# Attention scores made in four column strips of the matmul array, in a one-core transformer block

## The diff under test

Each score product of 128 keys is made as four products of 32 keys each. The four have the same moving operand (the queries), a quarter of the weights each, and write partitions 0 to 31, 32 to 63, 64 to 95 and 96 to 127 of the same PSUM columns. The mask products are split in the same way, each taking 32 columns of the identity. Only the last product of a chunk raises `scored`, as before. Value products, transposes, ACT, DVE and the loads stay as they are.

```diff
@@ -946,13 +946,16 @@
                         part = min(width - done, C - at % C)
-                        out = ps_s[:, c % 2, at:at + part]
                         masked = edge and done == 0
                         q = q_at + h * C + first + done
-                        ins = nc.tensor.matmul(out, k_rows[:, k_at + h * S + kb * P:k_at + h * S + (kb + 1) * P],
-                                               q_rows[:, q:q + part], start=True, stop=not masked)
+                        k = k_at + h * S + kb * P
+                        for b in range(0, P, CT):
+                            ins = nc.tensor.matmul(ps_s[b:b + CT, c % 2, at:at + part], k_rows[:, k + b:k + b + CT],
+                                                   q_rows[:, q:q + part], start=True, stop=not masked)
                         if masked:
-                            ins = nc.tensor.matmul(out[:, 0:P], ident_bf[:], mask[:], start=False, stop=True)
+                            for b in range(0, P, CT):
+                                ins = nc.tensor.matmul(ps_s[b:b + CT, c % 2, at:at + P], ident_bf[:, b:b + CT],
+                                                       mask[:], start=False, stop=True)
```

## The computation

```python
q = (x @ Wq + bq).reshape(b, s, H, HD).transpose(0, 2, 1, 3)   # H = 16, HD = 16, s = 4096
mask = cols <= rows + WINDOW                                   # WINDOW = 128
scores = jnp.einsum('bhqd,bhkd->bhqk', q, k) / jnp.sqrt(jnp.float32(HD))
scores = jnp.where(mask[None, None], scores, -jnp.inf)
attn = jax.nn.softmax(scores, axis=-1)
out = jnp.einsum('bhqk,bhkd->bhqd', attn, v)
```

## Baseline

| | us |
|---|---|
| median of 2 runs (2160.57 and 2161.64) | 2161.11 |
| the profiled execution | 2161.43 |
| its span, first to last instruction | 2159.7 |
| attention: first score product to last exponential | 220.8 to 1375.1 |
| PE busy in the whole span | 1945.6 (90%) |
| ACT busy in the whole span | 1349.6 (62%) |

### Its profile

How to read it: one execution, slowest core, us unless ns; L and a number is a source line. 1 busy time by engine, 2 the same in 40 slices (tenths; PEclk the granted TensorE clock), 3 DMA queues, 4 the chain that set the end, 5 groups by cost and what they waited for, 6 DMA issues and landing times. The chain is left out here.

```text
span 2159.7 us, 33152 instructions
## 1 busy us (share of the span) xinstructions
PE 1945.6 (90%) x11417; PEld 870.4 (40%) x11418; DVE 457.2 (21%) x1360; ACT 1349.6 (62%) x1633; POOL 206.6 (10%) x175
## 2 busy tenths in 40 slices
PE   4863999999999999999999999766299999999995
PEld 3532322223222223222232222255266677667764
DVE  4655000000000000000000000145333333333332
ACT  2432789998989988999988999532133333333331
POOL 1000000000000000000000000146312211221121
PEclk9985999999999999999999999876599999999998
DMA  4336310000300004000000000385422212221223
GB/s 137 124 129 121 70 38 8 9 9 16 76 16 9 8 9 84 9 8 9 8 23 16 8 9 1 116 293 192 146 41 34 34 32 33 33 34 32 34 32 95
DMA packets 83767, 115.15 MB, mean 53 GB/s; under 512 B 9372, under 2 KB 75612, under 8 KB 83036
## 3 DMA queue, kind: packets, MB, share of 16 engines
q1 hardware_dynamic: 66616, 90.97, 14.9%
q0 software_dynamic: 13296, 17.80, 4.8%
q10 hardware_dynamic: 3760, 5.03, 0.8%
HBM read 73.03 MB, written 40.74 MB: 53 GB/s over the span
## 5 line engine op out<-in xcount | busy, mean ns | idle before, releaser
L1034 ACT ACTIVATE at_probs<-at_scores 128x1536 f32<-128x1536 f32 (+2 forms) x756 | 1044.8, 1433 | 113.9 <-PE at_scores L955 55.8
L952 PE MATMUL at_scores<-at_q_rows,kept_k_rows 99*128 99x512 bf16 (+3 forms) x2480 | 613.6, 362 | 10.7 <-DMA at_q_rows<-q_parts 9.4
L969 PE MATMUL at_out<-at_probs,kept_v 128*17 128x512 f32 (+3 forms) x4832 | 593.1, 567 | 0.3 <-ACT at_probs L1034 0.3
L952 PEld LDWEIGHTS at_scores<-at_q_rows,kept_k_rows 99*128 99x128 bf16 x2480 | 193.6, 98 | 621.6 <-ACT at_probs L1034 429.6
L1741 ACT ACTIVATE ex_hT<-ex_ps_hT,kept_b 128x128 f32<-128x128 f32 x568 | 154.5, 383 | 375.1 <-PE ex_ps_hT L1698 375.1
L1706 PE MATMUL ex_ps_y<-kept_w,ex_hT 128*128 x1136 | 258.7, 381 | 2.5 <-ACT ex_hT L1741 2.5
L1687 PE MATMUL ex_ps_h<-kept_w,ex_xT 128*128 x568 | 259.9, 601 | 0.9 <-DVE ex_xT L1756 0.9
L1047 DVE COPY at_out_T<-at_out 128x512 f32<-128x512 f32 x32 | 22.1, 692 | 1047.7 <-PE at_out L969 1047.7
L1706 PEld LDWEIGHTS ex_ps_y<-kept_w,ex_hT 128*128 128x128 f32 x1136 | 211.4, 191 | 28.9 <-issue 2.7
L969 PEld LDWEIGHTS at_out<-at_probs,kept_v 128*17 128x17 f32 x4832 | 82.5, 95 | 218.1 <-issue 207.8
L1666 POOL DMA_INDIRECT sums<-ex_y,ex_answer_to x71 | 110.8, 1560 | 485.8 <-DVE ex_y L1798 485.8
(11 more groups left out here) (209 smaller groups left out, 990.4 us busy)
## 6 DMA issues: line engine op xcount, KB each, us to landing
kept_w<-in_W SPq DMA_DIRECT2D x16, 1024.0 KB, 10.2
ex_x_tile<-queue SPq DMA_DIRECT2D x72, 129.5 KB, 2.0
k_parts<-kparts SPq DMA_DIRECT2D x8, 768.0 KB, 3.7
q_parts<-qparts SPq DMA_DIRECT2D x8, 768.0 KB, 3.7
at_q_rows<-q_parts SPq DMA_DIRECT2D x32, 192.0 KB
kept_k_rows<-k_parts SPq DMA_DIRECT2D x4, 1120.0 KB
x_rows<-in_x SPq DMA_DIRECT2D x4, 1024.0 KB, 14.1
kept_k_rows<-k_parts SPq DMA_DIRECT2D x8, 512.0 KB
```

The costliest lines, as they stand in the source:

```text
L952: ins = nc.tensor.matmul(out, k_rows[:, k_at + h * S + kb * P:k_at + h * S + (kb + 1) * P], q_rows[:, q:q + part], start=True, stop=not ma ...
L969: ins = nc.tensor.matmul(ps_o[h * CT:h * CT + HD + 1, first:C], v[:, kb, g * GH + h, :], probs[:, slot, column:column + width], start=i == ...
L1034: nc.scalar.activation(probs[:, c % RING, 0:width], ps_s[:, c % 2, 0:width], ACT.Exp).then_inc(exped, 1)
```

## Measured

Run time went down by 2.5%.

The changed kernel takes 2107.64 us (median of 2104.93 and 2110.34) against 2161.11: a ratio of 0.9752, 95% interval 0.9727 to 0.9778. It is faster by 2.5%. The forecast was 2089 us. Some three quarters of the forecast gain came (53 of 72 us); the mechanism was the one forecast, and one loss was not foreseen at all.

The account below looks back on a forecast made before the run. PE was taken to set the pace in steady attention, ACT close behind. 171 cycles gaining 0.42 us give 72 us, the rest 0: 2161.4 - 72 = 2089 us; own range 2055 to 2118, widened to 2175 over rivals.

Parts of the forecast that it names:

- Gaps removed: Between whole-array scores and value products in strips: gaps of 0.095 and 0.12 us vanish, 120 us; transposes gain gaps, +4 us.
- Products added and weight loads: Score and mask products: four strips cost 0.215 us as one whole product does; their weight loads cost zero.
- What is late next: Steady cycles of four chunks: ACT with two score buffers becomes the bound, 5.45 us instead of 5.87, gain 72 us.
- The size of the sum: Whole kernel: 171 cycles gain 72 us, everything outside the cycles nets 0, giving 2089 us.
- narrow pieces: 672 mask and score pieces of 128 columns: eight instructions need 0.1 us, costing 27 us at most, 6 taken.
- The signs: Marks of being right in attention: it lasts near 1082 us, and the exponentials' idle time falls from 111 to about 40.
- Issue: PE's added instructions: 12 ns each, 320 at a pair's start take 3.8 of 5.55 us, so covered.
- Rival 2: Start of a pair: issue too slow, 36 ns per instruction, +190 us less 72, time 2280; chance 0.06.
- loads that don't hide: Rival at the 2976 groups of four: each shows one weight load of 0.1 us, time 2331; chance 0.06.
- strips at half speed: Rival in score strips: bfloat16 streams at half speed, cycle 7.74 us, time about 2500; chance 0.04.
- no effect: Rival at the gaps: they come from switching destination or shape and stay, time 2161; chance 0.02.
- Rival 4: Score groups cost about 0.015 us more, PE's cycle 5.34, narrow pieces their full 27 us, time 2127; chance 0.12.

Follow-up runs that it names:

- masks whole: The changed kernel with each mask product whole again (128 columns of weights), between score products in strips: 2217.75 us, 1.0254.
- halves: The changed kernel with score and mask products split into two of 64 keys instead of four of 32: 2177.00 us, 1.0063.
- keys late: The changed kernel with the next group's keys loaded in the iteration of tile 5 instead of tile 3: 2097.64 us, 0.9699.
- less work for ACT: The changed kernel with late key loads and, from the 13th chunk on, exponentials over at most 1024 of 1536 columns: 2042.82 us, 0.9452.

## Looking back

### Why the prediction was right, and where it was off

*Gaps removed.* Right, in place and price. Both gaps are gone in the changed kernel and return with the other widths that were tried (masks whole, halves). With ACT out of the way PE's cycle is 5.18 us instead of 5.86: 0.68 for six gaps, 0.11 each. That bfloat16 against 32-bit data is not the cause, which the earlier trace rows had told, was borne out by masks whole. The transposes got the gap that the prediction charged them with: in the changed kernel they start 0.33 us after the last scores (530.89 to 531.22).

*Products added and weight loads.* Right. A group of four takes 0.215 us and its loads hide. By the rule on row groups that the Trainium skill gives in "TensorE: Matmul & The Clock Gate", Part 3 (The mechanism), each group would have shown its load; here four strips with the same rows follow each other after 0.65 / 3 = 0.216 us with loads of 96 ns (9920 of them, which run four beside each other). The measurement decides against it for column strips.

*What is late next.* Right: ACT took over as the bound, with 5.47 us per cycle against the 5.45 worked out, and the two cycles in turn, 5.41 and 5.54, are those of the two score buffers (5.42 and 5.485 in the prediction). The cycle before was 5.86, not 5.87, so a cycle gained 0.39 instead of 0.42.

*The size of the sum.* Too large. 72 us were 171 cycles x 0.42. The rest of attention gained 917.0 - 863.5 = 53.5 us with keys late, as much as 137 full cycles of 0.39. I had counted all 512 full steps into steady cycles, but the first steps of each of the 32 pairs run inside the pair's start: 160 of the 756 chunks lie there, and the other 596 would be 149 cycles. The starts were put at 0 and gained 235.4 - 224.6 = 10.8, since the narrow pieces cost nothing. This PE timeline of the changed kernel shows them at the 0.06 us of the earlier trace rows, where the prediction had 0.1 for eight instructions:

```profile
303.36 0.24 PE L957 MATMUL at_scores<-kept_mask_kq,kept_ident_bf 128*32 128x128 bf16 x4
303.42 0.24 PE L953 MATMUL at_scores<-at_q_rows,kept_k_rows 99*32 99x128 bf16 x4
303.48 0.24 PE L957 MATMUL at_scores<-kept_mask_kq,kept_ident_bf 128*32 128x128 bf16 x4
```

Together 64 us against 72: without the stops the forecast would have been 8 us off. The signs were too hopeful in the same way. Attention lasts 1105 us, and 1090 with keys late, not 1082. ACT's idle time was to fall to 40 us; with keys late it is 68.1: the part that waits for unmasked scores fell from 52.1 to 15.8 us, but the part that waits for masks, at the starts of pairs, only from 55.8 to 45.6.

*Issue.* This is the step that failed. It asked how fast PE can issue, and there it was on the safe side: in a crowded start the changed kernel runs over 200 instructions in 2 us, under 10 ns each, where 12 were taken:

```profile
386.12:388.12 2.00, 2.00 (x108) 1.95 (x104) 0.00 (x0) 1.22 (x2) 0.00 (x0) 1.00 0.03 8
```

But it never asked where 18 thousand added instructions come from. They come by DMA, and at the start of tile 3 they came late beside the key load, which the change leaves alone. That cost 13 us in the profile (10 between the medians), found again by moving one load. Rival 2 had the right place (the start of a pair) and the wrong cause.

The other rivals fell: loads that don't hide and strips at half speed by the cycle of 5.18 with less work for ACT, and no effect by the gaps. Rival 4 could not be told from the forecast by the time alone: 2107.64 lies halfway between 2089 and its 2127. Its mechanism fell: groups that cost 0.015 more would have made PE's cycle 5.34, not 5.18, and the narrow pieces didn't cost their 27 us.

### What to carry to other kernels

Where small and large matmuls alternate and the profile shows PE busy without break, compare the step across the change with the step between two alike; where it is 0.1 us longer, give both the same strip width (32 and 32 was the pair that worked here), not just strips of some kind. Splitting instructions costs little in PE's time, but they have to be fetched: keep large loads away from places where many short instructions run, and look at the instruction queue's packets in the DMA view where an engine stops for "issue".

### What was not expected of the hardware

- Strips of 64 and of 32 columns are as foreign to each other as strips and the whole array: 0.11 and 0.095 us per change.
- PE stopped for 2.9 to 8.0 us in the midst of straight code because instructions came late behind a key load that held 85 to 91% of the DMA engines. From the packet ahead of it to the first stop, 256.3 to 269.85 us, PE still ran 245 matmuls and 238 loads:

```profile
256.30:269.85 13.55, 13.32 (x245) 5.25 (x238) 0.00 (x0) 12.70 (x11) 0.00 (x0) 1.00 0.92 138
```

  The Trainium skill, "Runtime: NRT & Kernel Launch", Instruction fetch mechanics, says that instructions come in blocks of 16 KiB, 256 instructions each. The 139 packets with 2.28 MB agree, 16.4 KB each. The 483 instructions are nearly two such blocks. The same section of the Trainium skill also says that fetching is hidden, as issue is slower than the refill; these stops of 2.9 to 8.0 us disagree.
- Two of the three stops of the changed kernel, 4.29 and 3.35 us, cost clock besides: 0.50 in the stretch after them, and the starts of tile 3 some 1.5 us more than the stop itself. After the one of 2.93 us the clock stayed at 1.00.
